# An early-fusion block on one core: the inner first layer leaves its bank through ScalarE, and GpSimd's casts of queries and keys come later

### Which function is being tuned?

```
q = jnp.einsum('bnsd,neod->bneso', sx, wq)
k = jnp.einsum('bnsd,nod->bnso', sx, wk)
v = jnp.einsum('bnsd,nod->bnso', sx, wv)
scores = jnp.einsum('bnesd,bntd->bnest', q, k) * d ** 0.5 + causal
att = jax.nn.softmax(scores, axis=-1)
qkv = jnp.einsum('bnest,bntd->bnesd', att, v)
...
hn = layernorm(mixed + resid, ln_g, ln_b)
fx = f_n.reshape(b, s, nh, d)
pm = fx == 0
hx = jnp.where(pm, 0.0, fx @ fc1_w.T + fc1_b)
hx = jax.nn.relu(hx)
hx = jnp.where(pm, 0.0, hx @ fc2_w.T + fc2_b)
hx = layernorm(hx + fx, fnorm_g, fnorm_b)
```

### Which lines change?

The zero mask of the inner network is no longer made by GpSimd as a bf16 tile (FMT goes away). ScalarE copies the first layer out of PSUM with a Relu in the slot of its matmul, and VectorE multiplies it in place, in SBUF, by the comparison of FXT with zero. The shared bank is handed on when the Relu is done, no longer after VectorE's operation. GpSimd's casts of queries and keys come 8 slots behind the projection, where they came 3 slots behind; VectorE's subtraction stays at 2. Several slot numbers move by one to five.

```diff
-        FMT = sb("FMT", [E, PADDED], BF16)
...
-        A_AT = (1, 3, 4, 6, 8, 9)
-
-        PROJ_AT = (22, 31, 38, 42, 65, 73)
-        V_AT, TURN_AT, RESID_AT = (3, 7), (17, 19), 20
-        DEN_AT, MIX_AT, Y_AT = 16, 31, 35
-        FX_AT, FC1_AT, FC2_AT, Z_AT = (49, 50), (52, 54), 60, 62
+        A_AT = (2, 3, 5, 6, 9, 10)
+        RELU_LAG, REST_LAG, CAST_LAG = 0, 2, 8
+
+        PROJ_AT = (22, 31, 38, 45, 65, 74)
+        V_AT, TURN_AT, RESID_AT = (3, 7), (16, 19), 20
+        DEN_AT, MIX_AT, Y_AT = 17, 31, 35
+        FX_AT, FC1_AT, FC2_AT, Z_AT = (49, 50), (52, 55), 60, 63
         FO_AT, FG_AT = (76, 77), 82
-        MAX0_AT, MAX1_AT = 62, 9
-        SPLIT0_AT, SPLIT1_AT = 50, 6
+        MAX0_AT, MAX1_AT = 67, 9
+        SPLIT0_AT, SPLIT1_AT = 55, 6
...
                         for idx, at in enumerate(PROJ_AT):
-                            if slot == at + OUT_LAG + 3:
+                            if slot == at + CAST_LAG:
...
-                        for c, at in enumerate(FX_AT):
-                            if slot == at + 1:
-                                lo, hi = halves(PADDED)[c]
-                                pool.wait_ge(S("fxt"), 2 * b + c + 1)
-                                at_least(pool, "hxt", 2 * (b - 1) + c + 1)
-                                apart(pool)
-                                pool.tensor_scalar(FMT[:, lo:hi], FXT[0:E, lo:hi], 0.0, 0.0, ALU.is_equal, ALU.is_equal).then_inc(S("fxt_mask"), 1)
-                                pool.wait_ge(S("fxt_mask"), 2 * b + c + 1)
...
+                        for c, at in enumerate(FC1_AT):
+                            if slot == at + RELU_LAG:
+                                lo, hi = halves(PADDED)[c]
+                                act.wait_ge(S("fc1_psum"), 2 * b + c + 1)
+                                at_least(act, "fc2_psum", b)
+                                act.activation(HXT[0:E, lo:hi], PS[0:E, MISC, 0:hi - lo], ACT.Relu).then_inc(S("fc1_relu"), 1)
...
                         for c, at in enumerate(FC1_AT):
-                            if slot == at + 1:
+                            if slot == at + RELU_LAG + 1:
                                 lo, hi = halves(PADDED)[c]
-                                dve.wait_ge(S("fc1_psum"), 2 * b + c + 1)
-                                dve.wait_ge(S("fxt_mask"), 2 * b + c + 1)
-                                stage(dve.scalar_tensor_tensor(HXT[0:E, lo:hi], PS[0:E, MISC, 0:hi - lo], 0.0, FMT[:, lo:hi],
-                                                               ALU.max, ALU.mult), "hxt")
+                                dve.wait_ge(S("fc1_relu"), 2 * b + c + 1)
+                                stage(dve.scalar_tensor_tensor(HXT[0:E, lo:hi], FXT[0:E, lo:hi], 0.0, HXT[0:E, lo:hi],
+                                                               ALU.not_equal, ALU.mult), "hxt")
...
-                                side_bank("hxt", 2 * b + c + 1)
+                                side_bank("fc1_relu", 2 * b + c + 1)
```

More of the change, by code:

```diff
@@ L930, in iteration @@
                         for idx, at in enumerate(PROJ_AT):
-                            if slot == at + OUT_LAG + 2:
+                            if slot == at + REST_LAG:
                                 half, c = PROJ_HALF[idx // 2], idx % 2
@@ L938, in iteration @@
                         for c, at in enumerate(PROJ_AT[:2]):
-                            if slot == at + OUT_LAG + 3:
+                            if slot == at + REST_LAG + 1:
                                 lo, hi = halves(SEQ)[c]
```

### What did one profiled run look like?

The page is one execution under the profiler, slowest core; times in us unless marked ns, Lnnn a source line. Parts: engine busy times, 40 slices in busy tenths (PEclk is TensorE's granted clock), DMA queues, the critical chain, the costliest instruction groups (busy, mean ns, idle before and its releaser), DMA issues.

```text
span 1584.4 us, 32935 instructions
## 1 busy us (share of the span) xinstructions
PE 1386.9 (88%) x12410; PEld 817.1 (52%) x12474; DVE 1217.2 (77%) x2383; ACT 926.8 (58%) x2039; POOL 787.6 (50%) x1004
## 2 busy tenths in 40 slices
PE   6995789989898989898998989898989898998753
PEld 4884445545455545454555545454555455544321
DVE  6773987878888888878797978788888888786332
ACT  3452156656665666666675657566656666565730
POOL 4543323364546564645455464645464646443533
PEclk8998999999999999999999999999999999999985
DMA  6203442323232322222232323232323222230000
GB/s 245 93 1 45 51 55 37 41 36 46 36 46 36 46 31 36 30 35 34 37 46 37 46 37 46 37 46 36 46 36 43 30 36 31 34 39 7 2 5 5
DMA packets 59638, 65.83 MB, mean 42 GB/s; under 512 B 20312, under 2 KB 58200, under 8 KB 58456
## 3 DMA queue, kind: packets, MB, share of 16 engines
q1 hardware_dynamic: 59048, 62.59, 26.8%
q10 hardware_dynamic: 432, 1.13, 0.2%
HBM read 13.31 MB, written 2.90 MB: 10 GB/s over the span
## 4 chain that ended last, share of the span: by engine, by line
PE 56%; DVE 22%; issue 10%; ACT 7%; POOL 4%; DMA 0%; SPq 0%; POOLq 0%; ACTq 0%; DVEq 0%
PE PS L1207 13%; PE PS L1169 10%; DVE NM L855 9%; PE PS L1184 9%; PE PS L1219 4%; ACT PT L672 4%; PE PS L1237 2%; PE PS L1187 2%; DVE NP L855 2%; POOL S L605 2%; DVE OT L869 2%; PE PS L1314 2%; PE PS L1298 1%; PE PS L1319 1%; PE PS L1332 1%
## 5 line engine op out<-in xcount | busy, mean ns | idle before, releaser
L672 ACT ACTIVATE PT<-PS 128x392 f32<-128x392 f32 (+3 forms) x1408 | 683.9, 522 | 288.1 <-PE PS L1169 280.3
L855 DVE TENSOR_REDUCE NM<-PS 128x1 f32<-128x452 f32 (+4 forms) x1216 | 684.9, 587 | 165.4 <-PE PS L1187 84.4
L1184 PE MATMUL PS<-KA,QA 125*128 125x452 bf16 (+5 forms) x2048 | 486.2, 289 | 39.6 <-DVE NM L855 14.1
L1169 PE MATMUL PS<-QA,KA 128*128 128x392 bf16 (+3 forms) x1344 | 459.3, 344 | 48.7 <-ACT PT L672 44.9
L514 POOL TENSOR_SCALAR_AFFINE_SELECT PT<-PT 128x512 f32<-128x512 f32 (+1 forms) x384 | 250.6, 662 | 278.8 <-ACT PT L672 273.1
L1207 PE MATMUL PS<-PT,VA 128*32 128x196 f32 (+4 forms) x5120 | 310.8, 365 | 34.2 <-POOL PT L514 34.2
L1169 PEld LDWEIGHTS PS<-QA,KA 128*128 128x128 bf16 (+1 forms) x1408 | 143.3, 103 | 231.7 <-ACT PT L672 148.6
L1184 PEld LDWEIGHTS PS<-KA,QA 125*128 125x128 bf16 (+1 forms) x2048 | 186.9, 100 | 144.7 <-DVE NM L855 51.6
L1207 PEld LDWEIGHTS PS<-PT,VA 128*32 128x32 f32 x5120 | 134.2, 109 | 191.6 <-issue 117.3
L1187 PE MATMUL PS<-MASKB,IDB 128*128 128x128 bf16 (+3 forms) x896 | 225.4, 252 | 0.0
L855 DVE TENSOR_REDUCE NP<-PS 128x2 f32<-128x392 f32 (+1 forms) x192 | 112.8, 601 | 34.5 <-PE PS L1187 34.4
(11 more groups left out here) (196 smaller groups left out, 1581.1 us busy)
## 6 DMA issues: line engine op xcount, KB each, us to landing
QA<-Q SPq DMA_DIRECT2D x192, 177.0 KB, 6.4
X<-in_x SPq DMA_DIRECT2D x8, 1176.0 KB, 7.0
KA<-K SPq DMA_DIRECT2D x128, 44.2 KB, 6.8
KA<-K2B SPq DMA_DIRECT2D x64, 44.2 KB, 7.0
MT<-MK SPq DMA_DIRECT2D x64, 44.2 KB, 4.3
out<-OUT SPq DMA_DIRECT2D x16, 160.0 KB
H<-in_txt SPq DMA_DIRECT2D x8, 256.0 KB, 7.3
QA<-NT SPq DMA_DIRECT2D x32, 33.2 KB
```

The source lines that it names most:

```text
L672: act.activation(PT[j][0:r, e0:e0 + ne, lo - j * P:lo - j * P + w], PS[0:r, ring_bank(S_BANKS, p, slot), 0:ne * w].rearrange("p (e w) -> p ...
L855: dve.tensor_reduce(dst, PS[0:r, ring_bank(M_BANKS, 1 - p, slot), 0:ne * w].rearrange("p (e w) -> p e w", e=ne), AX.X, ALU.max, negate=Tru ...
L1169: pe.matmul(PS[0:r, ring_bank(S_BANKS, p, slot), 0:ne * w], KA[p][:, n, j * P:j * P + r], QA[p][:, h0:h0 + ne, lo:lo + w], start=True, sto ...
L1184: mm = pe.matmul(bank[:, e * w:(e + 1) * w], QA[q][0:P - MROWS, n * EXPERTS + e0 + e, s0:s0 + r], KA[q][0:P - MROWS, n, lo:lo + w], start= ...
```

### What were the times without the change?

| | before |
|---|---|
| time, median of 3 | 1588.16 us (1587.59 to 1589.25) |
| the profiled execution: time / span | 1586.36 / 1584.4 us |
| TensorE matmul busy | 1386.9 us, 88% |
| VectorE busy | 1217.2 us, 77% |
| ScalarE busy | 926.8 us, 58% |
| GpSimd busy | 787.6 us, 50% |
| chain that ended last, by engine | PE 56%, DVE 22%, issue 10%, ACT 7%, POOL 4% |

### What happened to the run time?

Change in run time: -4.3%.

The changed kernel takes 1520.43 us (median; 1519.96 to 1521.56), against 1588.69 us for the kernel before on the same chip: a ratio of 0.9572, 95% interval 0.9556 to 0.9589. One batch now takes 79.5 us instead of 84.2.

The account below looks back on a forecast made before the run. TensorE was taken to bound the main loop, its matmuls busy for 88% of the span. Mask waits -22, bank -2 and Relu copies +8 summed to -16 us, giving 1572 us, range 1555 to 1590 us.

Parts of the forecast that it names:

- The mask waits as the thing to win: Main loop: TensorE's waits for GpSimd's causal masks are one of its two largest waits and what the change acts on.
- About 36 us in all: TensorE's matmul waits for GpSimd's causal masks: 29.3 us in a stretch of 1080 us, about 36 us over 16 batches.
- Only the casts and the mask tile were counted: GpSimd's list: later casts no longer stand before masks, and the inner network's mask tiles leave, 48 us of GpSimd work.
- -22 us for the mask waits: TensorE's waits for GpSimd's causal masks: about 60% of them were reckoned to go, -22 us.
- a reason for a slower outcome: GpSimd: power and exponentials, not casts, delay masks; 5 us won, Relu copies give +10, about 1598 us; slower 0.14.
- The Relu as a cost of 8 us: ScalarE: 32 Relu copies of 0.48 us, 15 us of work, about half of which reaches TensorE: +8 us.
- The earlier hand-over of the bank as 2 us: Inner network's shared bank: handing it on earlier gives some 2 us more, -2 us.

### Why the direction was right and the size was wrong

**The main cause.** Most of the 68 us went because GpSimd's causal masks are no longer late for TensorE's weighted sums: the weight loads of these sums waited 46.9 us for masks in a stretch of 1080 us before (about 13 of the 16 batches), and 4.2 us after. With the inner network alone put back as it was, the changed kernel still took 55 us less than the kernel before, with 5.0 us of these waits; the other 13 us belong to the earlier hand-over of the shared bank. Three kinds of work stood in front of late masks in GpSimd's list: the cast pairs of queries and keys, the mask tile of the inner network, and the power of the second inner norm, 4.2 us long. Each was moved or removed, and the gains don't add. With the casts moved alone the kernel took 1586.7 us, with the inner network's part alone 1587.8 us, both as before (1587.2 us); both together took 1564.0 us, and with the slot numbers 1520.4 us. With the casts alone the wait just went from one mask to the next: the cast that no longer held up slot 47 now stood with the mask tile in slot 50, and a wait of 1.92 us in the one place became one of 1.57 us in the other.

**The mask waits as the thing to win: right.** After the change they are nearly gone.

**"About 36 us in all" as what could be won: wrong, and the first mis-sized term.** It was taken from the wait of TensorE's matmuls (29.3 us in the stretch). The weight load in front of them waits for the same mask, and its row said 46.9 us; 16/13 of that are 58 us. The Trainium skill, page "Perfetto Trace Analysis", section "Tensor Engine Instruction (MATMUL, LD_WEIGHTS)", says that the end that the profiler gives a matmul is estimated from its size and not observed. The trace agrees that the idle time in front of a matmul is the weaker measure here: when the casts alone were moved, slot 47 got 1.61 us shorter on average, the weight loads' wait for the mask in it fell by 1.60 us, and the matmuls' by 1.42 us.

**Only the casts and the mask tile were counted: the step that failed most.** The sum, -22 us for the mask waits, -2 for the bank and +8 for the Relu copies, was for the lag and the inner network. These two, with the old slot numbers, gave -23 us, near the forecast of -16, but not by the parts as they were priced: each alone gave nothing. The moved slot numbers stood in the sum with nothing and without a reason, and about 44 us hang on them. The largest piece was to be seen in the diff and in GpSimd's timeline of the kernel before, where the power of the second norm stands in front of the mask of the last key tile, and a weight load waits for that mask:

```profile
939.10 4.19 POOL L605 TENSOR_TENSOR S<-S,NEG_HALF 128x24 f32<-128x24 f32 x1
943.26 0.42 POOL L514 TENSOR_SCALAR_AFFINE_SELECT PT<-PT 68x272 f32<-68x272 f32 x1
...
943.73 0.16 PEld L1207 LDWEIGHTS PS<-PT,VA 68*32 68x32 f32 x8 [0.98 <-POOL PT L514]
```

The diff starts this norm at slot 63 instead of 62, and the power then stands behind that mask. With that one number put back the changed kernel took 1548.4 us, and 27 us of the gain were gone. The prediction named a power in front of masks, and as a reason for a slower outcome, but not as something that the change moves.

**The Relu as a cost of 8 us: too high.** ScalarE does get 32 copies of 0.48 us, and its busy time grew by 13.8 us, but TensorE waited no longer for exponentials: 34.6 us in the stretch before and 34.1 after for the matmuls, 114.7 and 96.3 for their weight loads. The cost that shows is in slot 52, where the first of the two copies stands: 1.16 us with it and 0.93 without, about 4 us in 16 batches.

**The earlier hand-over of the bank as 2 us: mis-sized.** It was priced by the matmuls' wait of before (2.6 us in the stretch), where the second first-layer matmul stood in slot 54. The change moves it to 55, closer to the slot 57 in which TensorE needs the bank again. There the weight load waits 1.24 us for VectorE to have read the bank, and 0.23 us for ScalarE; slot 57 takes 1.94 or 0.77 us, which is 16 x 1.17 = 19 us. Less the 4 us of slot 52 that is 15 us; with the inner network put back as it was, the changed kernel took 1534.3 us, and 13 us of the gain were gone.

**What stays open.** With the second norm put back to 62, 1.4 of the 1.7 us that a batch loses lie in the slots of the late mask and of VectorE's pile-up behind it. The other slot numbers together are worth 16 to 18 us (1564.0 us with all of them old, 1548.4 us with the norm's alone old), and none was tried by itself. Of the 1.1 us that this is for a batch, the weight loads' wait for masks makes up 0.3, so some 10 us of the gain are not shown to come from the masks. Slots 47 and 69 lose 0.5 us each for a batch with them; where a projection or the first-layer matmul moved, what one slot loses its neighbours mostly gain (0.67 + 0.11 us in 42 and 43 against 0.56 + 0.34 us in 45 and 46; 0.96 us in 54 against 0.85 us in 55). Which number does it stays open.

### What carries over to other kernels?

An engine that is half idle can still set the pace when its list is in order and one kind of its work is waited for: write down what stands in front of each such piece, slot by slot, and read every moved number in a diff for whether it changes that order. Parts that take away waits of the same kind must be judged together: each alone measured nothing here (1586.7 and 1587.8 against 1587.2 us), both gave 23 us, and with the moved slot numbers 68 us. For what TensorE waits, read the weight loads' row beside the matmuls' (46.9 against 29.3 us here for the same masks).

### What did the runs show of the hardware?

GpSimd's times go by the kind of operation far more than by the amount of data: the power of 128 x 24 values takes 4.17 us, where the cast of 128 x 354 takes 0.49 us and a causal mask of 128 x 512 takes 0.64 us; the comparison with zero of 64 x 384 took 1.50 us there, and VectorE's comparison and product of the same shape 0.54 us. The same cast took 0.86 us in one place and 0.49 us in another of the same batch. In the first VectorE worked from SBUF to SBUF beside it, in the second it didn't; no run here tests that this is the reason. The Trainium skill, page "SBUF — State Buffer", section "SBUF: two separate sides", says that VectorE and GpSimd share a pair of ports under an exclusive lock, which would fit.
